# Edge counts of a graph network: one-hots in pairs as weights, dense one-hots as the moving side

## The edit

The sources' one-hots are now written by one comparison in the order (pair, lane, 2), so that TensorE reads a source one-hot, still the weights, with a step of two elements. The destinations' one-hots are written by a second comparison in the order (block, lane), so that TensorE reads the moving side without a step; there the edge's number is broadcast along the innermost dimension. Both halves of a buffer are written whole in the last group too, which had a narrower operation of its own. The numbers of the last group are therefore filled with -1 before they are placed, and the fill of all near numbers, which came later, goes.

```diff
                 with dve.If(is_in_order(dve) == 1):
+                    link(dve.memset(late_bf[:, (GRPS - 1) * 2 * LATE:], -1.0))
                     dve.wait_ge(self.got, 16 * WINDOWS)
...
-                    dve.memset(near_numbers(slice(0, GRPS)), -1.0).then_inc(self.taken, 1)
-                    dve.wait_ge(self.taken, taken[0] + 1)
...
-                            pe.wait_ge(self.taken, GRPS + n)
+                            pe.wait_ge(self.taken, GRPS + n - 1)
...
-        lane8 = slab_b[:, BLKS * P:BLKS * P + SPAN * P].bitcast(BF16).rearrange("p (l e) -> p l e", e=8)
+        lane2 = slab_b[:, BLKS * P:BLKS * P + P].bitcast(BF16).rearrange("p (l e) -> p l e", e=2)
...
-                        dve.tensor_copy(lane8, lane_bf[:].unsqueeze(2).to_broadcast([P, P, 8]))
+                        dve.tensor_copy(lane2, lane_bf[:].unsqueeze(2).to_broadcast([P, P, 2]))
...
-            hot = [a[:, :].bitcast(BF16).rearrange("p (l e) -> p l e", e=8) for a in spare]
+            hot = [a[:, 0:SPAN * P // 2].bitcast(BF16).rearrange("p (x l e) -> p x l e", x=2, e=2) for a in spare]
+            hot_d = [a[:, SPAN * P // 2:].bitcast(BF16).rearrange("p (x l) -> p x l", x=SPAN) for a in spare]
+            lanes = lane2.unsqueeze(1).to_broadcast([P, 2, P, 2])
+            lanes_d = lane_bf[:].unsqueeze(1).to_broadcast([P, SPAN, P])
...
-                                if g < GRPS - 1:
-                                    dve.tensor_tensor(hot[t % 3], lane8, numbers.unsqueeze(1).to_broadcast([P, P, 8]),
-                                                      ALU.is_equal).then_inc(hot_ready, 1)
-                                else:
-                                    dve.tensor_tensor(hot[t % 3][:, :, 0:8:4], lane8[:, :, 0:8:4],
-                                                      numbers[:, 0:8:4].unsqueeze(1).to_broadcast([P, P, 2]),
-                                                      ALU.is_equal).then_inc(hot_ready, 1)
+                                pairs_of = numbers[:, 0:SPAN].rearrange("p (x e) -> p x e", e=2).unsqueeze(2)
+                                dve.tensor_tensor(hot[t % 3], lanes, pairs_of.to_broadcast([P, 2, P, 2]), ALU.is_equal)
+                                dve.tensor_tensor(hot_d[t % 3], lanes_d,
+                                                  numbers[:, SPAN:].unsqueeze(2).to_broadcast([P, SPAN, P]),
+                                                  ALU.is_equal).then_inc(hot_ready, 1)
...
-                                    last = pe.matmul(cp[t % 2][:, u * P:(u + 1) * P], hot[t % 3][:, :, u],
-                                                     hot[t % 3][:, :, SPAN + u], start=True, stop=True)
+                                    last = pe.matmul(cp[t % 2][:, u * P:(u + 1) * P], hot[t % 3][:, u // 2, :, u % 2],
+                                                     hot_d[t % 3][:, u, :], start=True, stop=True)
```

## The program it belongs to

```python
h = jnp.maximum(_layernorm(x, axis=-1), 0.0)
h = h @ W_pre + b_pre
loop_mask = (src != dst).astype(h.dtype)[:, None]
for l in range(3):
    agg = segment_sum(h[src] * loop_mask, dst, num_segments=N)
    x_neigh = agg @ W_conv[l] + b_conv[l]
    h = relu(jnp.concatenate([x_neigh, h], axis=-1) @ W_upd[l] + b_upd[l])
x = x + h
```

## Where the time went without the edit

| What | Before |
|---|---|
| Median of three runs | 6672.03 us |
| Profiled execution, its own time | 6672.59 us |
| Span of its trace | 6669.6 us |
| First and last start of the counting matmuls (L1912) | 3301.1 and 4342.2 us |
| First and last start of the full one-hots (L1847), 624 of them | 3300.4 and 4304.2 us |
| First and last start of the narrow one-hots (L1850), 52 of them | 4305.8 and 4341.3 us |
| TensorE busy in 3700 to 3900 us | 199.10 of 200 us |
| VectorE busy in 3700 to 3900 us | 88.14 of 200 us |
| ScalarE busy in 3700 to 3900 us | 78.72 of 200 us |
| Granted clock in 3700 to 3900 us | 1.00 |
| DMA moved in 3700 to 3900 us | 82 GB/s |
| DMA moved in 4560 to 5130 us (passes without counting) | 197 GB/s |

### One profiled run, no edit

How to read it: one execution, slowest core, us unless ns; L and a number is a source line. 1 busy time by engine, 2 the same in 40 slices (tenths; PEclk the granted TensorE clock), 3 DMA queues, 4 the chain that set the end, 5 groups by cost and what they waited for, 6 DMA issues and landing times. The chain is left out here.

```text
span 6669.6 us, 131028 instructions
## 1 busy us (share of the span) xinstructions
PE 5118.5 (77%) x34325; PEld 4017.5 (60%) x34494; DVE 3895.6 (58%) x12908; ACT 2906.4 (44%) x6046; POOL 3074.8 (46%) x3290
## 2 busy tenths in 40 slices
PE   0013777777737777776599999999999689999997
PEld 0003777777736777776355555544544378888887
DVE  8874666666667777676644444500000278888887
ACT  4002444444424444444333333400000179999997
POOL 3652777777736777776000000000000058888885
PEclk9998999999968999898799999999999899999999
DMA  1002222222332222221022222255655334444444
GB/s 33 2 1 53 54 54 54 54 54 54 52 45 45 54 53 53 54 53 42 14 81 83 82 81 81 101 200 192 215 190 190 130 109 140 139 139 139 139 138 120
DMA packets 347635, 594.93 MB, mean 89 GB/s; under 512 B 76767, under 2 KB 222128, under 8 KB 347216
## 3 DMA queue, kind: packets, MB, share of 16 engines
q1 hardware_dynamic: 237024, 348.44, 15.5%
q0 software_dynamic: 110192, 242.20, 15.0%
HBM read 483.72 MB, written 107.48 MB: 89 GB/s over the span
## 5 line engine op out<-in xcount | busy, mean ns | idle before, releaser
L1317 POOL DMA_INDIRECT rings<-tab,stage_idx x1840 | 1780.0, 967 | 582.3 <-issue 561.4
L1278 POOL COPY stage_idx<-dst_idx 128x4 int32 (+1 forms) x220 | 87.9, 400 | 2226.8 <-POOLq L2192 2225.6
L1288 POOL DMA_INDIRECT rings<-tab,stage_idx x880 | 912.3, 1037 | 238.7 <-issue 200.4
L1583 PE MATMUL a_x<-quarter,rings 128*128 128x128 f32 x3680 | 862.8, 318 | 0.0
L1617 ACT ACTIVATE slab_b<-a_x 128x512 f32<-128x512 f32 x460 | 274.7, 597 | 1349.0 <-PE a_x L1585 1323.8
L1524 DVE SCALAR_TENSOR_TENSOR slab_acc<-slab_acc,slab_b,a_o 128x129 f32 x1840 | 638.2, 347 | 346.4 <-PE a_o L1603 266.2
L1582 PE MATMUL a_x<-far_bf,slab_b 128*128 128x128 bf16 x1840 | 418.5, 227 | 535.1 <-DVE slab_b L1510 293.9
L1585 PE MATMUL a_x<-own,quarter 128*128 x3680 | 757.8, 290 | 0.0
L1847 DVE TENSOR_TENSOR spare<-slab_b,late 128x1024 bf16<-128x1024 bf16 x624 | 430.7, 692 | 534.1 <-PE bs_c L1912 532.2
L1912 PE MATMUL bs_c<-spare 128*128 128x128 bf16 x2548 | 700.7, 407 | 7.8 <-DVE spare L1847 5.7
L1896 PE MATMUL bs_a<-rings,slab_a 128*128 128x512 bf16 (+1 forms) x1875 | 686.4, 368 | 12.0 <-DMA rings<-adjacency 6.7
(11 more groups left out here) (427 smaller groups left out, 10115.5 us busy)
## 6 DMA issues: line engine op xcount, KB each, us to landing
rings<-adjacency SPq DMA_DIRECT2D x338, 512.0 KB
adjacency<-rings SPq DMA_DIRECT2D x169, 512.0 KB, 2.6
rings<-in_edge SPq DMA_DIRECT2D x880, 64.0 KB
rings<-tab,stage_idx POOLq DMA_INDIRECT x2720
tab<-rings SPq DMA_DIRECT2D x52, 131.0 KB, 2.2
tab<-rings SPq DMA_DIRECT2D x26, 256.0 KB, 2.1
grouped<-slab_acc POOLq DMA_INDIRECT x245, 2.1
out<-slab_x SPq DMA_DIRECT2D x1, 3072.0 KB
```

Of the source, the lines that this page charges most:

```text
L1288: pool.indirect_dma_start(out=place[:, before, k, :], out_offset=None, in_=table, in_offset=bass.IndirectOffsetOnAxis(ap=stage[:, before, ...
L1317: pool.indirect_dma_start(out=place[:, r, k, :], out_offset=None, in_=table, in_offset=bass.IndirectOffsetOnAxis(ap=stage_idx[:, half * AR ...
L1583: pe.matmul(xp[r][:, k, :], ring[:, rr, k, D + 1:D + 2].to_broadcast([P, P]), quarter[:], start=False, stop=False)
```

## Forecast, written ahead of the run

TensorE was taken to bound the counting stretch. A gain of 393 us in the full steps, less 12 in the narrow group and 10 for fill and waits, made about 370 us: 6302 us predicted, range 6260 to 6390.

## On the chip

The edit saved 5.7% of the run time.

The changed kernel took 6293.36 us (median of four runs, 6286.38 to 6296.80), against 6671.41 us before (four runs). The ratio is 0.9433, with a 95% interval of 0.9416 to 0.9449: 5.7% faster, 378 us.

What follows compares the result with a forecast made beforehand.

Steps and rivals of the forecast that it cites:

- the full steps: Counting stretch: 624 steps at 0.98 us, 612 us instead of 1005, a gain of 393 us.
- the narrow group: End of the counting: 52 steps go from about 0.74 us to VectorE's 0.97, a loss of 12 us.
- the 10 us for fill and waits: Loss of 10 us taken off the gain for some fill and waits between engines.
- The main cause: Counting matmuls: the moving side's step of eight costs; read densely, four take 0.22 to 0.3 us instead of 0.91.
- TensorE's busy share: Counting stretch, 3300 to 4342 us: TensorE busy 99.5% of it, with VectorE idling 532 us behind it.
- Who leads afterwards: Counting step: TensorE falls to 0.9 or 0.95 us; VectorE, at 0.94 or 0.98, comes close or leads.
- The rates of the two comparisons: VectorE, 512 elements each: pairs keep the fast rate, about 0.34 us; the innermost broadcast loses it, 0.60 us.
- The way it would have been slower: Pair comparison at 1.4 us or more, VectorE's step 2.0 us, kernel near 6,990 us; chance of slower 0.03.

## Afterwards

### Why the prediction was right

**The outcome.** The forecast was 6302 us, a gain of 370; measured were 6293.36 us, a gain of 378. In terms of its sum, the full steps (four destination blocks each) gained 400 us where 393 had been forecast, and the narrow group (the last 52 steps, with one destination block) lost 15 where 12 had been; the 10 us for fill and waits did not come where they were put.

**The main cause.** In the kernel before, TensorE read the moving side of its counting matmuls with a step of eight bf16 elements, and 128 columns took 0.23 us instead of 0.055 to 0.06. With that read alone made dense, and all else as before, the kernel fell from 6676.74 to 6251.79 us. With the weights alone made dense it took 6666.35 us. Both kernels read other elements than the one-hots they should, so their counts are not the real ones; the number and size of their operations are kept. The forecast named this cause from the distance between dense 128-column matmuls elsewhere in the trace; that distance held. It put TensorE's busy share at 99.5% of the counting stretch; that holds for 3700 to 3900 us, and the whole stretch has 99.3% (1034.6 of 1042 us), which changes nothing.

**Who leads afterwards.** The forecast had TensorE at 0.9 to 0.95 us a step and VectorE at 0.94, or 0.98 with its small operations, and so took VectorE's number. Measured: 0.94 us for a plain step, and 605.7 us for the 624 full steps from the first pair comparison to the first of the narrow group (3298.4 to 3904.1 us), 0.971 each; 612 had been forecast. That VectorE binds was shown by taking the broadcast operand out of the second comparison (which then compares other values): the counting fell from 655.9 to 608.4 us, and a plain step from 0.94 to 0.87.

**The rates of the two comparisons.** The forecast split them, fast for the pairs and slow for the broadcast, 0.34 and 0.60 us from start to start. The timeline shows these two numbers. The sum came from the trace's neighbours on VectorE, whose starts lay 0.60 us apart while each lasted 0.68; adding the lengths (417 + 683 ns) would have given 1.10 us and a kernel some 100 us slower than the one measured.

**The narrow group.** It was to lose 12 us, from 0.74 to 0.97 us a step. First to last start went from 35.5 to 50.3 us (51 distances, 0.70 to 0.99 us each), a loss of 15. The 0.74 was too high a reading: the starts of the kernel before, 4305.8 and 4341.3 us, give 0.70.

**The ten microseconds of fill and waits.** The counting stretch held no such loss: it took 655.9 us, where the forecast's full steps (612) and narrow group (50) make 662 without the ten. Instead 8.6 us more stand in the last layer and just ahead of it, where no instruction was changed. From the last state matmul to the end of the trace it was 1428.6 us before and 1437.2 after, but 1424.7 in the kernel with all one-hots in pairs, 1432.9 with the second comparison's values packed, and 1429.0 and 1430.1 with one side of TensorE alone made dense. These do not follow the change: the 8.6 us are the scatter of single executions. That they came near the forecast's ten is luck; without them the gain would have been 387 us, against 370 forecast.

**The way it would have been slower.** It supposed that a run of two elements costs the pair comparison per element what the narrow one-hots had paid. In the kernel before these started about 0.59 us apart where none had to wait, 2.3 ns for each of 256 elements. Four in a row, the last with its full length of some 0.7 us:

```profile
4320.44 2.48 DVE L1850 TENSOR_TENSOR spare<-slab_b,late 128x256 bf16<-128x256 bf16 x4
```

The pair comparison did not pay that: 417 ns for 512, 0.34 us from start to start. The narrow form stepped four elements from each value to the next in what it wrote and in the lane numbers; the pairs lie side by side. No run took this difference apart further.

**The clock.** From 3320 us to the end of the full steps the granted clock was 1.00 (2.4 GHz, the upper of its two levels) before and after. In the first 20 us of the counting it was 0.76 before and 0.89 after, and in the narrow group 0.76 and 0.64, where VectorE's comparisons led in both. It has no part in the step of 1.57 or of 0.94 us.

**What the change left.** TensorE could have gone at 0.88 us a step. The dense second comparison kept it at 0.94, for 48 us of counting: 30 in the full steps, 18 in the narrow group. With all eight one-hots written in pairs by one comparison, and TensorE reading both sides with a step of two, the kernel took 6246.29 us, 0.9357 of the kernel before against 0.9433 for the change as made.

### What to carry to other kernels

Where small matmuls take longer than dense ones with as many columns, look at the step of the moving operand: the layout that suited the engine that writes may cost the one that reads several times over. Before an operation is split to mend that, look for an order that both engines take at full rate; here pairs, a step of two for the reader, served both, and the split put a slow comparison on the path. And read the lead from who waits (the weight loader's idle time), from the distance between starts on each engine, and not from the matmul's busy share, which stood at 99% when TensorE led and when it did not.

### What the runs showed of the hardware

- The moving operand of a bf16 matmul with 128 columns took 0.23 us at a step of eight elements (16 bytes), and 0.055 to 0.06 us at a step of one and of two. The Trainium skill has it on the page "SBUF — State Buffer", section "SBUF: two separate sides": accesses run at full bandwidth while at least two in a row fall in the same line of 16 bytes, and each access that crosses to a new line pays. The trace agrees: at a step of eight each element is in a line of its own; at a step of two, four share one. The same note gives 8 bf16 as the step that is free, and there the measurement differs: exactly that step cost four times as much. A step of four was not run on TensorE.
- The weights are far less sensitive: at the same step of eight a load's record was 145 ns against 107, and the kernel lost 10 us of counting, against 423 for the moving side (1041.1 to 618.3 us).
- VectorE's bf16 comparison of 512 elements took 683 ns with one operand broadcast innermost and 421 ns with both packed.
- The narrow one-hots before, 256 elements with a step of four on VectorE, took 781 ns and 0.59 us from start to start, more than 1024 side by side at 692 ns and as much as 512 with the innermost broadcast (0.60 us). At that step two elements in a row still lie in the same 16 bytes, and that did not make it cheap.
